# Four gather buffers instead of two, and two index tables made two batches of scatters earlier, in a graph network kernel

## The chip, the cores and the metric

One Trainium2 chip, one core of it. The metric is device time in microseconds (us) of one execution, the median of several runs. One further execution was taken with the hardware profiler; all rows below come from that one.

## What is computed

Four layers over a graph of 3125 nodes with 64 features and 103,125 directed edges, each layer with a LayerNorm and a ReLU in front and a residual behind. Only the last layer is touched here:

```python
z = jnp.concatenate([x_i, x_j, edge_attrs], axis=-1)      # x_i = h[src], x_j = h[dst], 32 edge features
h = jax.nn.sigmoid(z @ W_f + b_f) * jax.nn.softplus(z @ W_s + b_s)
message = jax.ops.segment_sum(h, source, num_segments=node_attrs.shape[0])
...
return node_attrs + normed
```

`z @ W` is split by the rows of `W`: a table P of `h` times the rows for the source node, a table Q of `h` times the rows for the destination node, and the 32 edge features times the rest. P stays on the chip; Q (3200 rows of 128 floats, 512 bytes each) is written to HBM as `table_q`, and each edge fetches the row of its destination node.

## The kernel before, in words

Engines run their own instruction streams and meet at semaphores; all waits are written out by hand. The whole kernel has two strands.

- **The dense strand** (PE, DVE, ACT): it builds an adjacency matrix of counts in SBUF (`adj`), then runs five rounds of aggregation and projection over it (lines 1129 to 1208). Line 700 is where DVE takes a projection out of PSUM; it runs 35 times and counts up `s_used`, which reaches 37 with the last (two more come from PE at the start). After the 35th, the memory of `adj` is free and is given to the views `M` of the last layer. Then the tables P and Q are made (lines 1210 to 1237, 754 to 774, 980 to 990).
- **The sorting strand** (POOL, with SP): 62 batches of 13 indirect DMAs, 806 in all, scatter the edge records (34 words: 32 features, source, destination) from their given order into `table_e` in HBM, sorted by source tile (`move`, lines 374 to 383, issued at 382). SP loads the records of a batch two batches ahead (lines 312 to 315). Each indirect DMA writes 128 rows.

When both strands are done the **edge stage** begins. `table_e` has 832 spans of 128 rows; every span holds edges of one tile of 128 source nodes. Rows that no edge went to hold the fill value, whose destination is row 0. Spans are taken four at a time, 208 groups, in this order:

- SP: `load` (335 to 338) fetches the records of a group into one of **four** payload slots `pay`. It waits for `s_tr` (the transposes of the group four back are done) and for `s_add` at `i*4 + (k+1)`, which is that the addition of the group four back is done; both semaphores start at 4.
- POOL: `gather` (407 to 414, issued at 412) waits for the payload and for `s_add`, then issues four indirect DMAs of 128 rows of `table_q` into one of **two** buffers `gq`, one DMA for each span. All 832 are written out one after the other, no loop.
- DVE: `source_rows` (790 to 799) makes one-hot rows of the source nodes from the payload; `add_rows` (801 to 807) adds the gathered rows to the sum in PSUM and counts up `s_add`; `softplus` and `message` (812 to 827) do the rest of the arithmetic.
- PE: transposes (1258, 1261), products with P and the edge weights (1274, 1277), scatter by a one-hot product (1288). ACT: copies, exp, log (994 to 1022).

The gather's second wait is one half of what the change touches. Before, `s_add` must be two groups behind the gather:

```python
pool.wait_ge(s_pay[k % 4], (i + k // 4) * 16 + 16)
pool.wait_ge(s_add, i * 4 + (k + 3))
```

The other half is what lies between the last scatter and the first gather in POOL's stream: two `iota` instructions (403, 404) that make the index tables `lane` and `span_no`. DVE waits for them (`s_io3`, line 775), makes `reached` from `span_no` (776), PE counts it over the tiles (1243), DVE turns the counts into the tile of each span (782, 783) and `lane` into PSUM (784), and clears `zeros` (787); PE then opens the PSUM accumulators (1248). Only behind that do the first group's one-hot rows (795, 798) and transposes run, because DVE and PE take their instructions in order. SP's first `load` waits until every scatter has landed (line 330).

Of the kernel before, what the change touches and what calls it, by code (L numbers as in the profile page):

```python
# [8 lines left out]
P = 128  # L9
# [34 lines left out]
PAYLOAD = EDGE_F + 2  # L44
BATCH = 13
BATCHES = COLS // BATCH
EARLY = 8
# [6 lines left out]
def gnn_program(nc, x, src_cols, dst_cols, dst_rows, src_lines, edges, e16, sage_wl, sage_bl, sage_wr, sage_we,  # L54
                sage_be, gcn_w, gcn_b, mean_wt, wf, bf_, ws, bs_, gamma, beta, out):
    f32, bf16, i32, i16 = mybir.dt.float32, mybir.dt.bfloat16, mybir.dt.int32, mybir.dt.int16
# [5 lines left out]
    with ExitStack() as ctx:  # L62
# [3 lines left out]
        def sem(name):  # L66
            return ctx.enter_context(nc.semaphore(name))
# [19 lines left out]
        def bank(b, n=512):  # L87
            return ps[:, 512 * b:512 * b + n]
# [48 lines left out]
                  for b in range(2))  # L137
# [2 lines left out]

        M = views(adj, [("p3", TILES * 3 * FEAT, bf16), 
                        ("lane", 2 * P, i16),
                        ("key", 4, i16), ("pay", 4 * 4 * PAYLOAD, f32), ("gq", 2 * 512, f32),
                        ("oh", 4 * 256, bf16), ("oht", 2 * 256, bf16), ("et", 4 * P, f32), ("w_edge", 2 * P, f32), ("wide", 2 * 512, f32),
                        ("ab", 2 * 512, f32), ("ln", 2 * 512, f32), ("gate", 2 * 256, f32), ("val", 2 * 256, f32),
                        ("hm", 2 * 256, f32),
# [77 lines left out]
        s_reach = sem("s_reach"); s_reached = sem("s_reached")  # L224
        s_wb0 = sem("s_wb0"); s_wb = sem("s_wb")

        s_pay = [sem(f"s_pay{b}") for b in range(4)]; s_g = [sem(f"s_g{b}") for b in range(2)]
        s_key = sem("s_key"); s_oh3 = sem("s_oh3"); s_tr = sem("s_tr"); s_ct = sem("s_ct"); s_z = sem("s_z"); s_add = sem("s_add")

        s_ab = sem("s_ab"); s_ex = sem("s_ex"); s_ln = sem("s_ln"); s_ga = sem("s_ga"); s_gt = sem("s_gt")  # L230
# [21 lines left out]
        def pair_of(name, b, n):  # L252
            return M[name][:, n * b:n * (b + 1)]
# [4 lines left out]
        def pay_of(slot):  # L258
            return pay(slot).rearrange("p (c w) -> p c w", c=4)

        def group_tiles(eng, i, k):

            _, tiles = nc.values_load_multi_w_load_instructions(M["tile_of"][0:1, ds(i * 16 + 4 * k, 4)], engines=(mybir.EngineType.PE,),
                                                                min_val=0, max_val=TILES - 1,
                                                                skip_runtime_bounds_check_because="a span's tile is a count of 1 to TILES tiles less one")
            return tiles
# [87 lines left out]
        @block.gpsimd  # L354
        def _(pool):
            g = nc.gpsimd
            g.iota(tmp_i[:], pattern=[[1, P]], base=0, channel_multiplier=-1)
            g.iota(S["win_i"][:, 0:WINDOWS], pattern=[[WIN, WINDOWS]], base=0, channel_multiplier=0)
            g.iota(S["win_i"][:, WINDOWS:2 * WINDOWS], pattern=[[WIN, WINDOWS]], base=WIN, channel_multiplier=0)
            g.iota(S["win_i"][:, 2 * WINDOWS:3 * WINDOWS], pattern=[[P, WINDOWS]], base=0, channel_multiplier=0)  # L360
            g.iota(pnum_i[:, 0:CPR], pattern=[[1, CPR]], base=1, channel_multiplier=CPR)
            g.iota(pnum_i[:, CPR:2 * CPR], pattern=[[-1, CPR]], base=CHUNKS, channel_multiplier=-CPR)
            g.iota(S["col_no"], pattern=[[1, COLS]], base=TABLE, channel_multiplier=0).then_inc(s_const, 1)
            g.iota(S["number"].rearrange("p (n c) -> p n c", c=BLOCK), pattern=[[1, P], [0, BLOCK]], base=0, channel_multiplier=0)
            g.iota(S["pair_no"], pattern=[[1, PAIRS]], base=1, channel_multiplier=0)
            g.iota(S["node_no"], pattern=[[P, TILES]], base=0, channel_multiplier=1)
            g.iota(S["edge_no"], pattern=[[1, 256]], base=1, channel_multiplier=0)
            g.iota(iota_at, pattern=[[1, P], [0, STILL]], base=0, channel_multiplier=0)
            g.iota(B["iota"], pattern=[[1, MOV]], base=0, channel_multiplier=0).then_inc(s_num, 1)

            pool.wait_ge(s_place, 1)
            pool.wait_ge(s_fill, 16)

            def move(lo, hi):
                for n in range(lo, hi):
                    b = n % 2
                    if BATCH * n == FIRST:
                        pool.wait_ge(s_place, 2)
                    pool.wait_ge(s_e32[b], 16 * (n // 2 + 1))
                    for c in range(BATCH):  # L380
                        at = edge_at[:, BATCH * n + c:BATCH * n + c + 1]
                        g.indirect_dma_start(out=table_e, out_offset=bass.IndirectOffsetOnAxis(ap=at, axis=0),  # L382
                                             in_=payload[:, b, c, :], in_offset=None).then_inc(s_moved[b], 16)

            move(0, EARLY)

            pool.wait_ge(s_lp, 1)
            pair_rows = dst_rows.rearrange("(r a) e -> r (a e)", a=2)
            for t in range(TILES):
                g.indirect_dma_start(out=W["rows"][:, 256 * t:256 * (t + 1)], out_offset=None, in_=pair_rows,  # L390
                                     in_offset=bass.IndirectOffsetOnAxis(ap=gat_i[:, t:t + 1], axis=0)
                                     ).then_inc(s_rows, 16)
            move(EARLY, EARLY + 4)

            pool.wait_ge(s_gat, 1)
            for t in range(TILES):
                g.indirect_dma_start(out=ecat[:, t, 0:EDGE_D], out_offset=None, in_=e16,
                                     in_offset=bass.IndirectOffsetOnAxis(ap=gat_e[:, t:t + 1], axis=0)
                                     ).then_inc(s_e16, 16)
            move(EARLY + 4, BATCHES)  # L400

            pool.wait_ge(s_used, LAYERS * GROUPS + 2)
            g.iota(M["lane"].rearrange("p (n c) -> p n c", c=4), pattern=[[1, P], [0, 4]], base=0, channel_multiplier=0)
            g.iota(M["span_no"], pattern=[[1, SPANS]], base=0, channel_multiplier=0).then_inc(s_io3, 1)
            pool.wait_ge(s_pq, 16 * GROUPS)

            def gather(i, k):
                pool.wait_ge(s_pay[k % 4], (i + k // 4) * 16 + 16)
                pool.wait_ge(s_add, i * 4 + (k + 3))
                for c in range(4):  # L410
                    at = pay_of(k % 4)[:, c, PAYLOAD - 1:PAYLOAD].bitcast(i32)
                    g.indirect_dma_start(out=pair_of("gq", k % 2, 512)[:, P * c:P * (c + 1)], out_offset=None,  # L412
                                         in_=table_q, in_offset=bass.IndirectOffsetOnAxis(ap=at, axis=0)
                                         ).then_inc(s_g[k % 2], 16)

            for n in range(FOURS):
                gather(n // 4, n % 4)

        @block.vector
        def _(v):  # L420
            dve = nc.vector
# [204 lines left out]
            for w in range(WINDOWS):  # L626
                b, more = w % 2, w + 1 < WINDOWS
# [173 lines left out]
            def add_rows(i, k):  # L801

                b = k % 2
                v.wait_ge(s_z, i * 4 + (k + 1))
                v.wait_ge(s_g[b], (i * 2 + k // 2) * 64 + 64)
                dve.tensor_tensor(bank(4 + 3 * b), bank(4 + 3 * b), pair_of("gq", b, 512),  # L806
                                  ALU.add).then_inc(s_add, 1)

            def by_chunk(name, b, n):
# [19 lines left out]
            source_rows(0, 0)  # L829
            source_rows(0, 1)  # L830
            add_rows(0, 0)
            with v.Fori(0, WHOLE) as i:
                for k in range(4):
                    source_rows(i, k + 2)
                    softplus(i, k)
                    add_rows(i, k + 1)
                    message(i, k)
            left = FOURS - 4 * WHOLE
            for k in range(left):
                if k + 2 < left:  # L840
                    source_rows(WHOLE, k + 2)
                softplus(WHOLE, k)
                if k + 1 < left:
                    add_rows(WHOLE, k + 1)
                message(WHOLE, k)
# [515 lines left out]
```

## Time and profile before

| what | value |
|---|---|
| median of 3 runs | 2264.31 us (2263.38 to 2265.33) |
| the profiled execution's own time | 2268.31 us |
| its span in the trace | 2266.5 us |
| first scatter to last scatter of POOL | 57.1 to 1169.1 us |
| first gather to last gather of POOL | 1173.7 to 2231.9 us |

The span is what the trace sees; the time of an execution is a little longer. Times in the rows count from the start of the span. In a row of the time line, the first two numbers are the start and the duration, "x1" is how many instructions were merged into the row, and in brackets stands how long the engine was idle before it and what it waited for; "issue" means nothing that the trace shows. A POOL row for an indirect DMA is the time in which POOL writes the DMA's descriptors; the transfer itself runs behind it.

### The profile page before, as it was taken

How to read it: one execution, taken by the hardware profiler on the slowest of the kernel's cores; microseconds unless marked ns; L12 is line 12 of the kernel's file. 1: busy time of each engine (PE TensorE's matmuls, PEld its weight loads, DVE VectorE, ACT ScalarE, POOL GpSimd, SP SyncE). 2: the span in 40 equal slices, each digit the busy share in tenths (PEclk: the TensorE clock that was granted, in tenths of full speed). 3: DMA queues.
4: the chain of work that ended last, by engine and by line, in shares of the span. 5: the costliest groups of instructions: out<-in, count | busy, mean ns of one | idle time of the engine just before them, and what ended most of it. 6: DMA issues, size and time to landing. Idle time of an engine off the chain costs nothing. (4 is left out here: it accounts for less than half of the span.)

```text
span 2266.5 us, 43810 instructions
## 1 busy us (share of the span) xinstructions
PE 1802.6 (80%) x11566; PEld 1350.6 (60%) x11567; DVE 1307.2 (58%) x3171; ACT 1281.3 (57%) x2327; POOL 1648.4 (73%) x1707
## 2 busy tenths in 40 slices
PE   1540388888886999999959888899889888888884
PEld 1540266666663555655547777677777777776773
DVE  8999699999993554112434444444444444444444
ACT  4110699999991000001127767677676776767763
POOL 1777777777777777777777777777777777777772
PEclk8555699999998999999857777867776777777875
DMA  9112101111111111111122222222222222222224
GB/s 298 30 26 72 26 15 31 27 27 31 27 27 40 31 27 30 27 27 30 27 59 65 68 64 66 64 66 67 64 67 64 67 66 65 66 65 66 66 65 38
DMA packets 199388, 121.81 MB, mean 54 GB/s; under 512 B 146943, under 2 KB 184687, under 8 KB 199284
## 3 DMA queue, kind: packets, MB, share of 16 engines
q0 software_dynamic: 54416, 72.15, 12.7%
q1 hardware_dynamic: 141652, 47.64, 9.6%
q10 hardware_dynamic: 3216, 0.82, 0.2%
q8 instruction: 43, 0.70, 0.1%
q14 instruction: 61, 0.50, 0.1%
HBM read 89.52 MB, written 30.95 MB: 53 GB/s over the span
## 5 line engine op out<-in xcount | busy, mean ns | idle before, releaser
L382 POOL DMA_INDIRECT table_e<-payload,edge_at x806 | 802.0, 995 | 293.9 <-issue 245.0
L412 POOL DMA_INDIRECT adj<-table_q,adj x832 | 786.6, 945 | 273.8 <-issue 263.9
L1088 PE MATMUL ps<-arena 128*128 128x416 bf16 (+1 forms) x1960 | 355.7, 337 | 180.7 <-DVE arena L608 111.8
L1274 PE MATMUL ps<-adj 68*128 68x256 f32 x832 | 374.2, 541 | 109.5 <-ACT adj L999 106.4
L1088 PEld LDWEIGHTS ps<-arena 128*128 128x128 bf16 x1960 | 256.2, 136 | 280.0 <-issue 220.6
L806 DVE TENSOR_TENSOR ps<-ps,adj 128x512 f32<-128x512 f32 x208 | 145.4, 699 | 341.6 <-DMA adj<-table_q,adj 332.2
L1277 PEld LDWEIGHTS ps<-adj 128*128 128x128 bf16 x2496 | 238.5, 124 | 102.1 <-issue 54.1
L1288 PEld LDWEIGHTS ps<-adj 128*128 128x128 f32 x1664 | 266.5, 242 | 37.8 <-issue 34.1
L1288 PE MATMUL ps<-adj 128*128 128x64 f32 x1664 | 273.9, 321 | 11.6 <-DVE adj L827 7.2
L1277 PE MATMUL ps<-adj 128*128 x2496 | 281.6, 267 | 0.0
L1274 PEld LDWEIGHTS ps<-adj 68*128 68x128 f32 x832 | 165.9, 247 | 133.8 <-ACT adj L999 90.3
L1006 ACT ACTIVATE adj<-ps 128x512 f32<-128x512 f32 x208 | 124.3, 597 | 201.6 <-DVE ps L806 201.2
L608 DVE TENSOR_SCALAR arena<-arena 128x800 bf16<-128x800 int16 x588 | 226.1, 424 | 1.5 <-issue 0.2
L817 DVE SCALAR_TENSOR_TENSOR adj<-ps,adj 128x256 f32<-128x256 f32 x208 | 88.3, 425 | 235.3 <-ACT adj L1010 233.0
L907 ACT ACTIVATE arena<-arena 128x800 bf16<-128x800 int16 x196 | 188.7, 963 | 17.2 <-PEq L1084 12.9
L1115 PE MATMUL ps<-adj,arena 128*128 128x512 bf16 (+1 forms) x875 | 178.4, 359 | 23.4 <-DVE arena L680 23.3
L1120 PE MATMUL ps<-adj,arena 128*65 128x512 bf16 (+1 forms) x875 | 175.6, 354 | 0.0
L910 ACT ACTIVATE arena<-arena 128x800 bf16<-128x800 bf16 x196 | 170.9, 872 | 6.2
L943 ACT COPY arena<-ps 128x512 f32<-128x512 f32 (+1 forms) x35 | 18.6, 532 | 257.6 <-PE ps L1120 257.6
L998 ACT COPY adj<-ps 128x512 bf16<-128x512 bf16 x208 | 120.9, 581 | 70.3 <-PE ps L1261 69.3
L1115 PEld LDWEIGHTS ps<-adj,arena 128*128 128x128 bf16 x875 | 78.9, 101 | 109.9 <-DVE arena L680 25.5
L1120 PEld LDWEIGHTS ps<-adj,arena 128*65 128x65 bf16 x875 | 88.8, 113 | 79.6 <-issue 2.5
(225 smaller groups left out, 2514.1 us busy)
## 6 DMA issues: line engine op xcount, KB each, us to landing
table_e<-arena SPq DMA_DIRECT2D x1, 14144.0 KB, 47.4
adj<-table_e SPq DMA_DIRECT2D x208, 68.0 KB
payload<-in_edges SPq DMA_DIRECT2D x62, 221.0 KB, 2.6
adj<-table_q,adj POOLq DMA_INDIRECT x832
table_e<-payload,edge_at POOLq DMA_INDIRECT x806, 2.2
table_q<-adj SPq DMA_DIRECT2D x6, 256.0 KB, 3.5
arena<-in_x ACTq DMA_DIRECT2D x1, 800.0 KB, 5.4
out_x<-arena SPq DMA_DIRECT2D x1, 448.0 KB
```

Source lines behind the costliest of these rows:

```text
L382: g.indirect_dma_start(out=table_e, out_offset=bass.IndirectOffsetOnAxis(ap=at, axis=0), in_=payload[:, b, c, :], in_offset=None).then_inc ...
L412: g.indirect_dma_start(out=pair_of("gq", k % 2, 512)[:, P * c:P * (c + 1)], out_offset=None, in_=table_q, in_offset=bass.IndirectOffsetOnA ...
L608: dve.tensor_scalar(oh_mv[:, k % RING, :], B["iota"], B["key_mv"][:, chunk_of(first, c)], None, ALU.is_equal).then_inc(s_oh, 1)
L806: dve.tensor_tensor(bank(4 + 3 * b), bank(4 + 3 * b), pair_of("gq", b, 512), ALU.add).then_inc(s_add, 1)
L907: a.activation(far[:, q, :], B["iota"], ACT.Abs, scale=-1.0, bias=B["key_mv"][:, chunk_of(first, c)]).then_inc(s_far, 1)
L910: a.activation(oh_mv[:, RING + 2 + q, :], far[:, q, :], ACT.Relu, scale=-1.0, bias=1.0).then_inc(s_aside, 1)
L1088: last = mm(adj_acc(b, h), low, oh_mv[:, slot, WIN * lo:WIN * hi], start=start, stop=stop)
L1115: mm(bank((GROUPS * l + g) % 2, cols(g)), y12[:, l % 2, k, :], A3[:, k, 512 * g:512 * g + cols(g)], start=(k == 0), stop=(k == TILES - 1))
L1120: last = mm(bank(2 + (GROUPS * l + g) % 2)[0:65, 0:cols(g)], y3[:, l % 2, k, 0:65], A3[:, k, 512 * g:512 * g + cols(g)], start=(k == 0), s ...
L1274: mm(bank(4 + 3 * b)[:, P * c:P * (c + 2)], pair_of("et", b, 2 * P)[0:2 * PAYLOAD, P * (c // 2):P * (c // 2 + 1)], w_edge, start=True, sto ...
L1277: last = mm(o, pair_of("oht", b, 512)[:, P * c:P * (c + 1)], M["p3"][:, ds(tiles[c] * (3 * P) + P * part, P)], start=False, stop=(c % 2 == ...
L1288: last = mm(ps[:, ds(tiles[c] * FEAT, FEAT)], pair_of("wide", b, 512)[:, P * c:P * (c + 1)], pair_of("hm", b, 256)[:, FEAT * c:FEAT * (c + ...
```

## The change

The buffer `gq` for gathered rows gets four places of 512 floats per partition instead of two, with a semaphore for each; the gather's wait on `s_add` goes from two groups back to four groups back; DVE's addition reads the place and the semaphore of `k % 4`. Apart from that, the wait for `s_used` and the two iotas move from behind the last batch of scatters to ahead of the last two batches.

```diff
-                        ("key", 4, i16), ("pay", 4 * 4 * PAYLOAD, f32), ("gq", 2 * 512, f32),
+                        ("key", 4, i16), ("pay", 4 * 4 * PAYLOAD, f32), ("gq", 4 * 512, f32),
...
-        s_pay = [sem(f"s_pay{b}") for b in range(4)]; s_g = [sem(f"s_g{b}") for b in range(2)]
+        s_pay = [sem(f"s_pay{b}") for b in range(4)]; s_g = [sem(f"s_g{b}") for b in range(4)]
...
-            move(EARLY + 4, BATCHES)
+            move(EARLY + 4, BATCHES - 2)
 
             pool.wait_ge(s_used, LAYERS * GROUPS + 2)
             g.iota(M["lane"].rearrange("p (n c) -> p n c", c=4), pattern=[[1, P], [0, 4]], base=0, channel_multiplier=0)
             g.iota(M["span_no"], pattern=[[1, SPANS]], base=0, channel_multiplier=0).then_inc(s_io3, 1)
+            move(BATCHES - 2, BATCHES)
             pool.wait_ge(s_pq, 16 * GROUPS)
 
             def gather(i, k):
                 pool.wait_ge(s_pay[k % 4], (i + k // 4) * 16 + 16)
-                pool.wait_ge(s_add, i * 4 + (k + 3))
+                pool.wait_ge(s_add, i * 4 + (k + 1))
                 for c in range(4):
                     at = pay_of(k % 4)[:, c, PAYLOAD - 1:PAYLOAD].bitcast(i32)
-                    g.indirect_dma_start(out=pair_of("gq", k % 2, 512)[:, P * c:P * (c + 1)], out_offset=None,
+                    g.indirect_dma_start(out=pair_of("gq", k % 4, 512)[:, P * c:P * (c + 1)], out_offset=None,
                                          in_=table_q, in_offset=bass.IndirectOffsetOnAxis(ap=at, axis=0)
-                                         ).then_inc(s_g[k % 2], 16)
+                                         ).then_inc(s_g[k % 4], 16)
...
-                v.wait_ge(s_g[b], (i * 2 + k // 2) * 64 + 64)
-                dve.tensor_tensor(bank(4 + 3 * b), bank(4 + 3 * b), pair_of("gq", b, 512),
+                v.wait_ge(s_g[k % 4], (i + k // 4) * 64 + 64)
+                dve.tensor_tensor(bank(4 + 3 * b), bank(4 + 3 * b), pair_of("gq", k % 4, 512),
```

## Rows read from the trace of the kernel before

**Rows 1.** The page: span, busy time of the engines, chain that ended last.
```profile
span 2266.5 us, 43810 instructions
PE 1802.6 (80%) x11566; PEld 1350.6 (60%) x11567; DVE 1307.2 (58%) x3171; ACT 1281.3 (57%) x2327; POOL 1648.4 (73%) x1707
POOL 32%; issue 13%; PE 1%; DVE 1%; DMA 1%; ACT 0%; POOLq 0%; DVEq 0%; ACTq 0%
```

**Rows 2.** Groups of instructions, POOL, 1205 to 2215 us.
```profile
L412 POOL DMA_INDIRECT adj<-table_q,adj x798 | 754.4, 945 | 256.0 <-issue 252.6 <-DVE ps L806 3.4
```

**Rows 3.** Time line, POOL, the four gathers at the head of a group that came late.
```profile
1187.35 0.94 POOL L412 DMA_INDIRECT adj<-table_q,adj  x1 [3.92 <-DVE ps L806]
...
1192.71 0.95 POOL L412 DMA_INDIRECT adj<-table_q,adj  x1 [0.68 <-DVE ps L806]
...
1198.05 0.95 POOL L412 DMA_INDIRECT adj<-table_q,adj  x1 [0.64 <-issue]
...
1203.59 0.95 POOL L412 DMA_INDIRECT adj<-table_q,adj  x1 [0.85 <-DVE ps L806]
```

**Rows 4.** Time line, POOL: first and last of seven pauses, and the last group's head.
```profile
1321.65 0.95 POOL L412 DMA_INDIRECT adj<-table_q,adj  x1 [2.10 <-issue]
...
2172.74 0.95 POOL L412 DMA_INDIRECT adj<-table_q,adj  x1 [2.04 <-issue]
...
2227.24 0.95 POOL L412 DMA_INDIRECT adj<-table_q,adj  x1 [1.05 <-DVE ps L806]
```

**Rows 5.** Time line, POOL, from the last scatter to the first gathers.
```profile
1168.19 0.96 POOL L382 DMA_INDIRECT table_e<-payload,edge_at  x1 [0.30 <-issue]
1169.16 1.60 POOL L403 IOTA adj<- 128x512 int16 x1
1170.73 0.82 POOL L404 IOTA adj<- 128x832 int32 x1
1173.68 0.98 POOL L412 DMA_INDIRECT adj<-table_q,adj  x1 [2.13 <-issue]
1174.96 0.96 POOL L412 DMA_INDIRECT adj<-table_q,adj  x1 [0.30 <-issue]
```

**Rows 6.** The first loads of the edge stage (time line, SP), and SP's waits.
```profile
1170.82 27.08 SPq L337 DMA_DIRECT2D adj<-table_e  x7
...
SPq L330 <- DMA table_e<-payload,edge_at: 27.3, 1, 27.3
```

**Rows 7.** DMA issues, 1100 to 1240 us: KB each, median us to landing.
```profile
table_e<-payload,edge_at POOLq DMA_INDIRECT x53, 2.1
...
payload<-in_edges SPq DMA_DIRECT2D x3, 221.0 KB, 2.7
```

**Rows 8.** Time line, POOL, 26 scatters before the end; DVE, the last L700.
```profile
1134.24 0.96 POOL L382 DMA_INDIRECT table_e<-payload,edge_at  x1 [0.30 <-issue]
...
1124.75 0.22 DVE L700 TENSOR_TENSOR arena<-ps,scale 128x64 f32<-128x64 f32 x1
```

**Rows 9.** Time line, DVE, 1154 to 1192 us: preparation and the first two additions.
```profile
1154.33 0.88 DVE L774 TENSOR_TENSOR adj<-adj 128x512 bf16<-128x512 f32 x2
1171.58 0.64 DVE L776 TENSOR_SCALAR adj<-adj 25x832 f32<-25x832 int32 x1 [16.37 <-POOL adj L404]
...
1178.88 0.16 DVE L795 TENSOR_TENSOR adj<-adj 128x4 int16<-128x4 int32 x1 [0.28 <-PEq L1249]
...
1185.90 0.70 DVE L806 TENSOR_TENSOR ps<-ps,adj 128x512 f32<-128x512 f32 x1 [5.87 <-PE ps L1277]
...
1191.27 0.70 DVE L806 TENSOR_TENSOR ps<-ps,adj 128x512 f32<-128x512 f32 x1 [1.05 <-PE ps L1277]
```

**Rows 10.** Time line, a late group's last gather (POOL) and its addition (DVE).
```profile
2205.24 0.95 POOL L412 DMA_INDIRECT adj<-table_q,adj  x1 [0.30 <-issue]
...
2207.86 0.70 DVE L806 TENSOR_TENSOR ps<-ps,adj 128x512 f32<-128x512 f32 x1 [1.60 <-DMA adj<-table_q,adj]
```

**Rows 11.** Time line, the last gather (POOL), the last two additions (DVE).
```profile
2230.99 0.95 POOL L412 DMA_INDIRECT adj<-table_q,adj  x1 [0.30 <-issue]
...
2232.20 0.70 DVE L806 TENSOR_TENSOR ps<-ps,adj 128x512 f32<-128x512 f32 x1 [2.97 <-DMA adj<-table_q,adj]
...
2240.27 0.70 DVE L806 TENSOR_TENSOR ps<-ps,adj 128x512 f32<-128x512 f32 x1 [4.63 <-DMA adj<-table_q,adj]
```

**Rows 12.** Time line, POOL, scatters beside DVE's work on P (first, second of five).
```profile
1146.89 1.34 POOL L382 DMA_INDIRECT table_e<-payload,edge_at  x1 [0.30 <-issue]
1148.54 1.50 POOL L382 DMA_INDIRECT table_e<-payload,edge_at  x1 [0.30 <-issue]
```

## The prediction

> **What bounds the kernel now.** I read the page first. POOL is not the busiest engine by the sum, PE is, but the chain that ended last is POOL and "issue", 45% of the span together, with all others at 1% or less [rows 1]. So the second question is what POOL does between its instructions. The view of groups answers it for the edge stage: 798 gathers of 945 ns each, with 256.0 us idle between them, 252.6 us of which waits on nothing visible [rows 2]. That is 0.945 + 0.32 = 1.27 us a gather, and the usual spacing on the time line is 1.25 us. POOL issues one gather behind the other with a fixed step; a group of four costs 5.0 us, whatever PE, DVE and ACT do. The reader should see that only 3.4 us in this stretch are waits for the addition of line 806, the wait that the change loosens.
>
> Third, I listed on the time line every gather whose step was over 1.30 us. There are twelve. Four are at the heads of groups 2 to 5 [rows 3], seven are pauses of 2.01 to 2.22 us, 112 gathers apart, and one is the head of the last group [rows 4]. Taking 0.30 us as the normal gap, the four cost 3.62 + 0.38 + 0.34 + 0.55 = 4.89 us, the seven 12.7 us, the last 0.75 us. Check: first to last gather is 2230.99 - 1173.68 = 1057.3 us [rows 5, 11], and 831 steps of 1.25 us are 1038.8; the difference, 18.5, is 4.9 + 12.7 + 0.75 but for rounding. So this is the whole stock from which two more buffers could pay.
>
> **The first part: four buffers.** Why there is hardly a wait in the steady state: the last gather of a group ends at 2206.19, its addition starts at 2207.86 and is done at 2208.56 [rows 10]. The gather that needs this addition stands one group (5.0 us) further back than the next one, at 2211.5. Two buffers leave 2.9 us of slack, so a deeper queue gains nothing there. At the start it does. The first addition ends at 1186.60, because the preparation behind the iotas runs until 1178.9 and the first one-hot rows, transposes and products come behind it [rows 9]; group 2 was due 3.6 us before it got going. With the wait four groups back, groups 2 and 3 need no addition of this stage at all, and group 4 needs the first one: 15 us later than group 1 begins. Removed: **4.89 us**.
>
> The head of the last group is another matter. Its gathers are issued by 2231.94, yet the last addition can start only at 2240.27, 8.3 us behind, where the ordinary distance is 1.67 us [rows 10, 11]. The last groups' transfers queue; the addition before it started at 2232.20, after the last group had begun to issue. The transfers set the end, not the issue. I count nothing for the 0.75 us; the bounds are 0 and 0.75 us of gain.
>
> The pauses stay. Each falls between the first and second gather of a group, where no wait stands, so buffers can't remove them.
>
> **The second part: the iotas go ahead of 26 scatters.** Those are two batches of 13; the 26th scatter from the end starts at 1134.24 [rows 8]. The wait for `s_used` moves with them: the last L700 ends at 1124.97, so POOL finds it met with 9.3 us to spare, and nothing is paid for it. The iotas take from 1169.16 to 1171.55, **2.39 us** [rows 5]. POOL has no idle time ahead of its last scatter in which to hide that, so the 26 scatters come 2.39 us later.
>
> Before, the iotas were free. They ran while the last scatter was landing: it ended at 1169.15, SP's wait for all scatters ended with the load at 1170.82, and the first gather started at 1173.68, 2.86 us behind that load [rows 5, 6]. The iotas' end at 1171.55 was not the last of these. Last scatter to first gather is 4.53 us, and neither landing (2.1 us for a scatter, 2.7 us for a load of a similar kind [rows 7]) is touched by the change. So the first gather goes from 1173.68 to 1176.07: a loss of 2.39 us.
>
> Its bounds: if the payload came sooner than the first gather shows (2.1 us after the load, the shortest landing in [rows 7], and 0.30 us of issue), the old first gather was held 0.5 us by something else and the loss is 1.9 us. If POOL needs the 2.13 us seen behind the iotas [rows 5] to go from an iota to a DMA, and not to wait for data, the loss is 2.39 + 2.13 - 0.30 = 4.2 us. I take 2.39, because load plus landing explain the gap without such a cost.
>
> What the early iotas buy: DVE is through with P at 1155.2 and waited 16.4 us for them [rows 9]. Its preparation now starts there and takes 7.3 us until the first one-hot rows could begin (1171.58 to 1178.88), so it is done at 1162.5, ahead of the first payload. From then on, by old distances: payload at about 1175.8, one-hot rows to first addition 1185.90 - 1178.88 = 7.0 us [rows 9], so it starts at 1182.8 and ends at 1183.5. That is 3.1 us sooner than before, but POOL would hardly notice: with four buffers it needs this addition only at group 4, which is due at 1176.07 + 20 = 1196.1. Without the early tables the first addition would end at 1186.6, still in time. The two parts overlap; the second removes a wait that the first has removed already, and its 2.39 us is paid all the same.
>
> SP's load of the reused payload slot for group 4 waits for the same addition: 1183.5 plus 2.86 us is 1186.4, 9.7 us before its gather. PE takes 5.37 us a group at first (1185.90 to 1191.27) against POOL's 5.0, which eats 0.37 us of that a group; the late heads of [rows 3] end after group 5, so PE gains on POOL again from there.
>
> **The sum.** -4.89 + 2.39 - 0 = **-2.5 us**. The profiled execution took 2268.31 us, 4.0 us above the median of 2264.31; a fixed number of microseconds is carried over to the median: 2261.8 us. With the bounds, the gain lies between 0.7 us (loss of 4.2) and 3.7 us (loss of 1.9, tail 0.75). About 0.2%, 4.5 us, is what a measurement of this kernel can tell from no change; the forecast is below that.
>
> **Against the change, a rule.** DVE's work on P slows POOL here: five scatters from 1146.89 on took up to 1.50 us instead of 0.96, 2.3 us in all [rows 12]. The change puts DVE's preparation beside scatters too, about 3.6 us of it. But in the old order that preparation ran beside gathers, and the second gather took 0.96 us [rows 5]; so I add nothing. If the preparation slowed the scatters as the work on P does, by up to the same 2.3 us, the sum would be -0.2 us. The Trainium skill (GPSIMD Engine Reference, 1. Specifications) says that GpSimd shares SBUF interfaces with VectorE and that the two contend when VectorE runs in a two-port performance mode or with two inputs in SBUF. The slow scatters beside DVE's two-input work agree with it; whether the preparation falls under it, the new trace will show.
>
> **The rivals.**
> - *The wait moves to the payload slots* (chance 0.07). Those are still four, and the load's own wait is the same count as the gather's new one. If the load came late, the 4.89 us would stay and only the 2.39 us of the iotas be added: 2266.7 us, slower. It decides where the first addition plus a load comes later than 1196.1; the rows put it at 1186.4. This is also the case in which the change does not do what it says.
> - *DVE's preparation slows the scatters* (0.07): -0.2 us, 2264.1 us, as worked out above.
> - *The `s_used` wait binds* (0.04). Every us that the last L700 ends after 1134.2 is added to the end. It would take over 9.3 us of delay to begin, and some 16 us to come out 4.5 us slower, 2268.8 us; nothing in the dense strand is moved.
> - *The seven pauses hang on the two buffers* (0.08): they are a whole number of groups apart, 28. Without them -2.5 - 12.7 = -15.2 us, 2249.1 us. Against it: they come behind a group's first gather, not ahead of it.
>
> **How the numbers follow.** The forecast's own case has 0.74: 2264.31 less 3.7 to 0.7 us, plus 1.0 us either way for the spread of the runs shown (2263.38 to 2265.33), gives 2259.6 to 2264.6. With the second rival the range goes to 2265.1 at the top, and holds 0.81. Faster by over 0.2%: the pauses, 0.08, and 0.04 for the favourable edge of the forecast, 0.12. Slower: the `s_used` case and a little of the first rival, 0.05. The rest, 0.83, is no difference that can be told.
>
> **What would show it.** Right: the iotas at 1134.2, L776 at about 1155.2, the first gather at 1176.1, no step over 1.30 us at the heads of groups 2 to 5, seven pauses as before, the last gather at 2230.99 + 2.39 - 4.89 - 0.75 = 2227.7, and the last addition at 2237.8 with the transfers again behind the issue. Wrong in the start: a gap ahead of group 4 that ends with a load, or scatters of 1.5 us after 1155. Wrong in the iotas: a gap of 2 us behind them, or a first gather less than 2 us later. Wrong in the tail: a last addition that moves with the last gather.

## The result, and the profile after

The changed kernel takes 2248.78 us (median of four runs, 2248.61 to 2250.62) where the kernel before takes 2264.82 us beside it: a ratio of 0.9934, 95% interval 0.9922 to 0.9946. That is 16.0 us less, where 2.5 us were forecast. The profiled execution took 2248.67 us, its span 2246.9 us.

The page of the changed kernel: span, busy times, the chain that ended last, POOL's group of gathers.

```profile
span 2246.9 us, 43810 instructions
PE 1795.3 (80%) x11566; PEld 1345.7 (60%) x11567; DVE 1307.1 (58%) x3171; ACT 1282.2 (57%) x2327; POOL 1645.0 (73%) x1707
POOL 33%; issue 12%; DMA 1%; DVE 1%; PE 1%; ACT 0%; POOLq 0%; DVEq 0%; ACTq 0%
L413 POOL DMA_INDIRECT adj<-table_q,adj x832 | 785.1, 944 | 257.7 <-issue 254.3
```

The instruction counts are those of [rows 1] and the busy times within 0.5% of them; POOL with its issue is still the chain. What went is idle time of POOL. The view of groups over the same 1205 to 2215 us as in [rows 2] shows 808 gathers in place of 798, with 246.3 us idle in place of 256.0:

```profile
L413 POOL DMA_INDIRECT adj<-table_q,adj x808 | 762.4, 944 | 246.3 <-issue 242.9 <-DVE ps L807 3.4
```

The time line of POOL says where. (Lines from 405 on stand one further down than before.) In turn: the iotas and the scatter behind them; the last scatter and the first gather; the end of group 1 and the head of group 2; the three gathers around the place of the first pause, the 112th to 114th; the last gather.

```profile
1132.45 0.95 POOL L382 DMA_INDIRECT table_e<-payload,edge_at  x1 [0.30 <-issue]
1133.41 1.60 POOL L403 IOTA adj<- 128x512 int16 x1
1134.98 0.82 POOL L404 IOTA adj<- 128x832 int32 x1
1135.97 0.98 POOL L382 DMA_INDIRECT table_e<-payload,edge_at  x1 [0.17 <-issue]
...
1169.07 0.95 POOL L382 DMA_INDIRECT table_e<-payload,edge_at  x1 [0.30 <-issue]
1174.45 0.97 POOL L413 DMA_INDIRECT adj<-table_q,adj  x1 [4.42 <-issue]
...
1183.23 0.95 POOL L413 DMA_INDIRECT adj<-table_q,adj  x1 [0.30 <-issue]
1184.48 0.95 POOL L413 DMA_INDIRECT adj<-table_q,adj  x1 [0.30 <-issue]
...
1313.05 0.94 POOL L413 DMA_INDIRECT adj<-table_q,adj  x1 [0.30 <-issue]
1314.30 0.94 POOL L413 DMA_INDIRECT adj<-table_q,adj  x1 [0.30 <-issue]
1315.54 0.94 POOL L413 DMA_INDIRECT adj<-table_q,adj  x1 [0.30 <-issue]
...
2211.84 0.94 POOL L413 DMA_INDIRECT adj<-table_q,adj  x1 [0.30 <-issue]
```

Group 2 starts on time, where [rows 3] has 3.92 us; and the 114th gather, ahead of which [rows 4] has 2.10 us, has its 0.30. No step from gather to gather in the whole stage is over 1.30 us: all seven pauses are gone, the last group's late head too. First to last gather takes 2211.84 - 1174.45 = 1037.4 us, against 1057.3 [rows 5, 11]. The 19.9 us less are the 4.89 of the late heads, the 12.7 of the pauses, the 0.75 of the last head, and a usual step that is shorter by under 0.002 us, 831 times. The first gather comes 0.77 us later, the stretch behind the last one is 0.45 us shorter: 19.6 us for the profiled pair (the execution of before was 3.5 us above the 2264.82), 16.0 for the medians.

### The profile page after: what moved, and what is told of

Its sections match the earlier page's. It is cut to its first block and busy times, and to the rows that moved or that the text cites. A ratio compares the mean times of both kernels' runs of the same rounds, so it can differ in the third digit from the quotient of the medians.

```text
span 2246.9 us, 43810 instructions
## 1 busy us (share of the span) xinstructions
PE 1795.3 (80%) x11566; PEld 1345.7 (60%) x11567; DVE 1307.1 (58%) x3171; ACT 1282.2 (57%) x2327; POOL 1645.0 (73%) x1707
## 5 line engine op out<-in xcount | busy, mean ns | idle before, releaser
L382 POOL DMA_INDIRECT table_e<-payload,edge_at x806 | 799.5, 992 | 294.2 <-issue 245.0
## 6 DMA issues: line engine op xcount, KB each, us to landing
table_q<-adj SPq DMA_DIRECT2D x6, 256.0 KB, 3.3
```

## The experiments

The kernel before ran beside each; its medians were 2263.05 us (e1 to e4), 2264.17 (e5 to e8), 2264.9 (e9 to e12) and 2264.14 (e13 to e15). "Pauses" are steps like those of [rows 4]. In `pool.wait_ge(s_add, i * 4 + (k + n))`, n = 3 is the wait two groups back, 2 three back, 1 four back and 4 one back. POOL's queue (POOLq in the rows, the sequencer in the expectations) is what takes POOL's instructions in order and meets its waits; its lead is how long before a group's first gather it passes that group's wait.

### Which part of the change

**e1: the changed kernel with the iotas behind the last scatter again.**

```diff
-            move(EARLY + 4, BATCHES - 2)
+            move(EARLY + 4, BATCHES)
...
-            move(BATCHES - 2, BATCHES)
```

> The changed kernel with the two iotas back behind the last scatter; only the four buffers and the loosened wait are left of the change. Theory 'lead' (POOL's sequencer is stuck for some 6.7 us once every 26 to 28 groups in both kernels, and POOL stands still only where the sequencer is less than that ahead of it: 3.0 us before, 12.9 us after): no pause of 2 us, sequencer 12 to 13 us ahead, no late heads; first gather at 1173.7 as before, so 4.9 + 12.7 + 1.4 us (the step is 1.248 instead of 1.250 us in the changed kernel's trace) = 19 us under the kernel before, 2245 to 2247 us, 1 to 3 us under the changed kernel. Rival 'placement' (the early iotas took the pauses away): seven pauses stay, 2264.8 - 4.9 = about 2260 us.

Measured: 2247.11 us, ratio 0.9927 (0.9913 to 0.994). No pause, no late head. The first part of the change has the whole gain.

**e2: the kernel before with the iotas moved**, the same edit the other way round.

> The kernel before with only the iotas moved ahead of the last two batches of scatters, still two buffers. Theory 'lead': seven pauses of about 2 us stay, sequencer 3 us ahead; the late heads of groups 2 to 5 go, since the first addition is done by 1183, and the first gather is later by 0.8 to 2.4 us; so 2.5 to 4 us under the kernel before, 2261 to 2262.5 us. Rival 'placement': the pauses go, about 2249 us.

Measured: 2260.95 us, ratio 0.999 (0.9981 to 0.9999). The late heads of groups 2 to 5 are gone; the seven pauses stay, 2.03 to 2.21 us each. So the iotas' move alone brings about what I forecast for the whole.

**e3 and e4: the changed kernel with the wait two, and three groups back.** In the first part there are still three edits: two more buffers, two more semaphores, and the longer wait. I had seen that POOL's queue passes the gather's wait 3.0 us before the group begins in the kernel before and 12.9 us in the changed one (medians), and that in both, seven times, some 6.7 us pass between two such waits in place of 5.0. The rows of POOL's queue at that wait in the kernel before, 1314 to 1324 us, around the first pause (two passages, with the start of the first and of the last):

```profile
L409 POOLq EVENT_SEMAPHORE  x2: 17/17/17, 1315.5 to 1322.4; - x2
```

6.9 us from the wait of group 28 to that of group 29. So my theory was that in the changed kernel the pauses are still there, hidden by the longer lead. The edit of e3; in e4 it is `k + 2`:

```diff
-                pool.wait_ge(s_add, i * 4 + (k + 1))
+                pool.wait_ge(s_add, i * 4 + (k + 3))
```

> The changed kernel with four buffers and four semaphores, but the gather waits for the addition two groups back, as before. Theory 'lead': the sequencer is 3.0 us ahead again, seven pauses of about 2 us come back, 28 groups apart, and the time is that of the iotas alone, 2261 to 2262.5 us. Rival 'buffers' (it is the reuse of a destination or of its semaphore after two groups that costs, not the wait): no pauses, about 2249 us.

> The changed kernel, the gather waits for the addition three groups back. Theory 'lead': the sequencer is 8 us ahead, more than the 5 to 6.7 us for which it is stuck, so POOL shows no pause; time as the changed kernel, 2248 to 2250 us; the sequencer's own late waits (6.6 us instead of 5.0 between two) are still there. If the lead has to be over 10 us, pauses of 1 us or less remain, 2250 to 2256 us. Rival 'buffers': no pauses either.

Measured: e3 2248.27 us, ratio 0.9933 (0.9918 to 0.9948), with a lead of 3.0 us; e4 2248.67 us, 0.9938 (0.9923 to 0.9954), with 8.0 us. No pause in either, and no such stretch of the queue either. The theory of the lead falls: with the old wait and the old lead the pauses are gone all the same. The longer wait gives nothing that the medians can tell. It does keep the last group's head on time, which in e3 is late again (a step of 1.93 us), but that is worth nothing at the end: the last addition starts 27.6 us after the first gather of group 204 in e3, 27.7 us in e4.

### Buffers or semaphores

**e5: the kernel before with four semaphores**, and nothing else. **e6: the changed kernel with two semaphores and the old wait.**

```diff
-        s_pay = [sem(f"s_pay{b}") for b in range(4)]; s_g = [sem(f"s_g{b}") for b in range(2)]
+        s_pay = [sem(f"s_pay{b}") for b in range(4)]; s_g = [sem(f"s_g{b}") for b in range(4)]
...
-                                         ).then_inc(s_g[k % 2], 16)
+                                         ).then_inc(s_g[k % 4], 16)
...
-                v.wait_ge(s_g[b], (i * 2 + k // 2) * 64 + 64)
+                v.wait_ge(s_g[k % 4], (i + k // 4) * 64 + 64)
```

> The kernel before with one edit: the gathers count on four semaphores by turns instead of two; the buffers stay two, the wait two groups back, the index tables behind the last scatter. Theory A (the seven pauses come where a group's gathers count again on the semaphore on whose last count the wait hangs): no pause, about 1.8 us each less, and the late heads stay: 2250 to 2252 us. Theory B (they come where the gathers write again the buffer that was just read): all seven pauses stay, within 1.5 us of the kernel before.

> The changed kernel's four buffers and its early index tables, with two semaphores and the wait two groups back. Theory A (the semaphore): the seven pauses are back, 2260 to 2262 us, as with the index tables moved alone. Theory B (the buffer): no pause, 2247 to 2249 us.

Measured: e5 2250.74 us, ratio 0.9941 (0.9925 to 0.9958); e6 2261.64 us, 0.9989 (0.998 to 0.9999). The time line of POOL in e5: the late head of group 2, which alone of the four is left, and the place of the first pause (the third of the lower rows is the 114th gather).

```profile
1186.30 0.94 POOL L412 DMA_INDIRECT adj<-table_q,adj  x1 [3.96 <-DVE ps L806]
...
1314.89 0.94 POOL L412 DMA_INDIRECT adj<-table_q,adj  x1 [0.30 <-issue]
1316.14 0.94 POOL L412 DMA_INDIRECT adj<-table_q,adj  x1 [0.30 <-issue]
1317.38 0.94 POOL L412 DMA_INDIRECT adj<-table_q,adj  x1 [0.30 <-issue]
```

The same place in e6, with four buffers:

```profile
1312.74 0.94 POOL L413 DMA_INDIRECT adj<-table_q,adj  x1 [0.30 <-issue]
1315.71 0.94 POOL L413 DMA_INDIRECT adj<-table_q,adj  x1 [2.04 <-issue]
```

It is the crossed pair that decides: four semaphores on two buffers have no pause, two semaphores on four buffers have all seven. The same shows in the group of gathers over the same 980 us, 1215 to 2195, here of the kernel before, of e5 and of e6:

```profile
L412 POOL DMA_INDIRECT adj<-table_q,adj x774 | 731.8, 945 | 248.6 <-issue 245.9 <-DVE ps L806 2.7
```

```profile
L412 POOL DMA_INDIRECT adj<-table_q,adj x786 | 741.7, 944 | 239.6 <-issue 239.0 <-DVE ps L806 0.6
```

```profile
L413 POOL DMA_INDIRECT adj<-table_q,adj x776 | 732.2, 944 | 249.0 <-issue 248.1 <-DVE ps L807 0.9
```

With four semaphores 10 to 12 gathers more fit into the stretch, at 1.25 us each: about the 12.7 us. Every kernel with two semaphores and full gathers shows 773 to 776 there (e15, with its other order of waits, aside), every one with more shows 785 or 786.

**e9: the changed kernel without its buffers and its wait**: e5's edit and e2's together.

> The changed kernel without its buffers: two buffers and the wait two groups back as in the kernel before, with the four semaphores and the early index tables. If the whole gain is the semaphores' (some 13 us) and the index tables' (some 2 us): 2247.5 to 2250 us, no pause, the same as the changed kernel. If the buffers give something of their own beside that: 2251 us or more.

Measured: 2251.45 us, ratio 0.9941 (0.9924 to 0.9958), above the first range and at the foot of the second; no pause. Its profiled execution had a span of 2247.6 us against 2246.9, and one late step, 0.95 us ahead of the last group. The two ratios are 0.0007 apart (1.6 us), with intervals 0.0024 and 0.0034 wide: the medians can't tell nothing from a few us. By the two profiled executions the buffers and the longer wait give 0.7 us. So the semaphores have by far the most of the gain; that the buffers give nothing at all isn't shown.

### What it is about the semaphores

**e7: the kernel before, waiting for the logarithm of the group two back**, so that a semaphore rests longer before its next use. **e8: five fulfilled waits more in each group**, so that more instructions pass POOL's queue.

```diff
-                pool.wait_ge(s_add, i * 4 + (k + 3))
+                if 4 * i + k >= 2:
+                    pool.wait_ge(s_ln, i * 4 + (k - 1))
```

```diff
                 pool.wait_ge(s_add, i * 4 + (k + 3))
+                for _ in range(5):
+                    pool.wait_ge(s_pq, 16 * GROUPS)
```

> The kernel before, with the gathers of a group waiting for the logarithm of the group two back, which follows its addition, in place of the addition. Theory C (the pause needs the reuse to follow closely on the last completion, and a microsecond or two more is enough): the sequencer no longer stands, the late heads grow somewhat, 2250 to 2254 us. Theory D (what matters is how many groups back the reuse is, not how soon it comes): seven pauses stay and are longer by what the wait takes of the lead of 3 us, 2263 to 2275 us.

> The kernel before, with five waits more in each group of gathers on POOL, all of them long fulfilled. Theory E (the pauses come with every so many instructions on POOL's queue): with nearly twice the instructions in a group they come twice as often, some 14 groups apart, 10 to 14 us slower. Theory F (they come with every so many gathers): still 28 groups apart, within 2 us of the kernel before.

Measured: e7 2269.81 us, ratio 1.0023 (1.0013 to 1.0033): seven pauses, 28 groups apart, of 2.04 to 2.20 us; the rest is later heads (6.84 us ahead of group 2). They are there, but no longer than before, so D is right in one half only; C falls. e8 2263.8 us, ratio 1.0 (0.999 to 1.001), the pauses still 28 groups apart. By the trace the five waits come to two rows of POOL's queue more in a group (three in place of one, beside the four gathers), not to nearly twice the instructions; counted by instructions the pauses would then be 20 groups apart. So it isn't instructions that are counted.

**e10: the kernel before with a semaphore for each of the four gathers of a group**, by turns of two groups. **e13: three semaphores**, A, B, A, C.

```diff
-        s_pay = [sem(f"s_pay{b}") for b in range(4)]; s_g = [sem(f"s_g{b}") for b in range(2)]
+        s_pay = [sem(f"s_pay{b}") for b in range(4)]; s_g = [[sem(f"s_g{b}{c}") for c in range(4)] for b in range(2)]
...
-                                         ).then_inc(s_g[k % 2], 16)
+                                         ).then_inc(s_g[k % 2][c], 16)
```

```diff
-                                         ).then_inc(s_g[k % 2], 16)
+                                         ).then_inc(s_g[(0, 1, 0, 2)[k % 4]], 16)
```

(DVE's waits follow: four of 16 in e10, the semaphore and the count of the group in e13.)

> The kernel before, with eight semaphores instead of two, one for each of the four gathers of a group, by turns of two groups: each is still used again two groups later, which is as far back as the wait goes. Theory A (the distance between a semaphore's uses must be longer than the wait's): the seven pauses stay, 2262 to 2266 us. Theory G (the number of semaphores, or how much is counted on one, decides): the pauses go or come a quarter as often, 2250 to 2255 us.

> The kernel before with three semaphores: the groups count on A, B, A, C by turns, so that A is used again two groups later and B and C four. Theory H (a pause needs that, when a group starts, every semaphore but the group's own has gathers under way; with three there is always one at rest): no pause, 2250 to 2253 us. Theory A (a semaphore used again as soon as the wait allows makes the pause; A is such a one in half of the groups): pauses remain, at groups of even number, 2257 to 2265 us.

Measured: e10 2252.85 us, ratio 0.9949 (0.9932 to 0.9966); e13 2250.62 us, 0.9941 (0.9924 to 0.9958). No pause in either. Their gathers over 1215 to 2195 us, e10 and then e13:

```profile
L412 POOL DMA_INDIRECT adj<-table_q,adj x786 | 741.6, 943 | 239.5 <-issue 223.7 <-DVE ps L807 15.8
```

```profile
L412 POOL DMA_INDIRECT adj<-table_q,adj x785 | 740.8, 944 | 239.3 <-issue 238.1 <-DVE ps L806 1.2
```

In both, semaphores are used again exactly two groups later, as far back as the wait goes; theory A falls twice.

**e15: the kernel before with the wait one group back**, so that nothing is under way when a group starts. **e14: e1 with sixteen semaphores**, one for each gather of four groups.

```diff
-                pool.wait_ge(s_add, i * 4 + (k + 3))
+                pool.wait_ge(s_add, i * 4 + (k + 4))
```

```diff
-        s_pay = [sem(f"s_pay{b}") for b in range(4)]; s_g = [sem(f"s_g{b}") for b in range(4)]
+        s_pay = [sem(f"s_pay{b}") for b in range(4)]; s_g = [[sem(f"s_g{b}{c}") for c in range(4)] for b in range(4)]
```

> The kernel before with the wait for the addition of the group just before, so that no gather is under way when a group starts; two semaphores. Much slower, 2600 to 2900 us, as landing and addition are now in line with the gathers. Theory H: no step inside a group is longer than 1.3 us. If two semaphores always bring the pauses: a step of 3 us inside a group some every 28 to 29 groups.

> Four buffers, the wait four groups back, the index tables behind the last scatter, and a semaphore for each of the four gathers of each of the four groups. The time stays at 2245 to 2249 us in any case, as the sequencer is 13 us ahead and POOL never stands. Theory H: the sequencer's waits pass every 5 us, without the seven stretches of 6.6 us. If the semaphores' distance of four groups against the wait four back is what matters: the seven stretches stay, 26 groups apart.

Measured in e15: 2829.72 us (one run). The time line of POOL at group 28; the first row is the group's head, which waits for the addition, the second its next gather:

```profile
1395.07 0.94 POOL L412 DMA_INDIRECT adj<-table_q,adj  x1 [3.02 <-DVE ps L806]
1398.25 0.94 POOL L412 DMA_INDIRECT adj<-table_q,adj  x1 [2.23 <-issue]
```

Seven such pauses of 2.23 us, 28 groups apart as ever, though the wait leaves no gather in flight when a group starts. Theory H falls. In time the groups are now 7.7 us apart, so the pauses keep to the number of gathers, not to the clock.

e14 took 2247.97 us (one run). Here the rows to read are those of POOL's queue at the gather's wait, in the changed kernel from 1300 to 1309 us and in e14 from 1299 to 1307 us (two passages in each, first and last start):

```profile
L410 POOLq EVENT_SEMAPHORE  x2: 17/17/17, 1301.3 to 1307.9; - x2
```

```profile
L409 POOLq EVENT_SEMAPHORE  x2: 17/17/17, 1300.2 to 1305.2; - x2
```

In the changed kernel the queue needs 6.6 us from the wait of group 28 to the next, and so at every 26th group; POOL doesn't notice, as the queue is some 13 us ahead of it. In e14 the passages are 5.0 us apart, and none of the seven stretches is left.

**e11: the kernel before with gathers of 64 rows**; the rows 64 to 127 of each span are left out, so its time isn't that of the whole work.

```diff
-                    at = pay_of(k % 4)[:, c, PAYLOAD - 1:PAYLOAD].bitcast(i32)
-                    g.indirect_dma_start(out=pair_of("gq", k % 2, 512)[:, P * c:P * (c + 1)], out_offset=None,
+                    at = pay_of(k % 4)[0:64, c, PAYLOAD - 1:PAYLOAD].bitcast(i32)
+                    g.indirect_dma_start(out=pair_of("gq", k % 2, 512)[0:64, P * c:P * (c + 1)], out_offset=None,
```

> The kernel before, with gathers of the first 64 rows of each span; the other 64 rows are left out. If the pauses come by the rows that the gathers have asked for: 56 groups apart, three of them. If they come by the number of gathers: 28 groups apart, seven. The time says nothing here, as a gather of half the rows has another price.

Measured: 2217.3 us (one run). Six pauses, 31 groups apart (124 gathers, where full gathers have 112), each of 1.07 to 1.22 us. The first:

```profile
1332.68 0.91 POOL L412 DMA_INDIRECT adj<-table_q,adj  x1 [0.30 <-issue]
1334.70 0.89 POOL L412 DMA_INDIRECT adj<-table_q,adj  x1 [1.11 <-issue]
```

Neither expectation holds. Half the rows halve the pause beyond the normal gap (1.8 to 0.8 us) but move it by a tenth only.

### The end of the kernel

**e12: e1, with the fill rows of a span asking for eight node rows by turns.** The forecast held that the last group's addition is set by slow transfers. By the inputs, the last 13 of 832 spans hold no edge, so all their rows fetch row 0 of the table.

```diff
+            for r in range(1, FILL):
+                dve.memset(fill[:, r, EDGE_F + 1:EDGE_F + 2], 256 * r)
             dve.memset(fill[:, :, EDGE_F:EDGE_F + 1], PAD).then_inc(s_fs, 1)
```

> The changed kernel with the index tables behind the last scatter, and with the rows that fill up a span asking for eight different node rows in place of row 0. If the last groups' transfers are slow because every row of the last 13 spans, which hold no edge, asks for the same row of the table: their additions come about as far behind their gathers as the others, and the end comes 4 to 7 us sooner, 2240 to 2244 us. If it is anything else: 2246 to 2249 us.

Measured: 2241.23 us, ratio 0.9894 (0.9878 to 0.9911), the fastest here. The last two additions in the changed kernel, whose last gather starts at 2211.84:

```profile
2214.26 0.70 DVE L807 TENSOR_TENSOR ps<-ps,adj 128x512 f32<-128x512 f32 x1 [3.33 <-DMA adj<-table_q,adj]
2220.61 0.70 DVE L807 TENSOR_TENSOR ps<-ps,adj 128x512 f32<-128x512 f32 x1 [2.91 <-DMA adj<-table_q,adj]
```

and in e12, POOL's last gather and DVE's last two additions:

```profile
2210.54 0.94 POOL L412 DMA_INDIRECT adj<-table_q,adj  x1 [0.30 <-issue]
...
2208.23 0.70 DVE L808 TENSOR_TENSOR ps<-ps,adj 128x512 f32<-128x512 f32 x1 [1.63 <-DMA adj<-table_q,adj]
2213.13 0.70 DVE L808 TENSOR_TENSOR ps<-ps,adj 128x512 f32<-128x512 f32 x1 [1.46 <-DMA adj<-table_q,adj]
```

The last addition comes 2.6 us behind the last gather instead of 8.8, and the additions are 4.9 us apart instead of 6.4: it was the one row that all asked for.

## Why the prediction was wrong

- **The step that failed** is "The pauses stay. Each falls between the first and second gather of a group, where no wait stands, so buffers can't remove them." Its last clause held: buffers don't remove them (e6). But the first part of the change has three edits, and I costed two of them, the buffers and the wait; the two more semaphores stand in the diff and have no term in the sum. They alone are worth 13.4 us (2264.17 to 2250.74 in e5), the 12.7 us that I had measured and written off. That no wait stands at that place was no reason either: the queue is held between two of its waits (1315.5 to 1322.4 us above), so it can be held at a gather itself. I had noted what spoke against my view, that the pauses are a whole number of groups apart, and gave it 0.08.
- **The rival of that name** came out at 2249.1 us against 2248.78, with the right sum and the wrong reason: it is not the two buffers on which the pauses hang. That it meets the median to 0.3 us is luck in part, as the profiled pair, where its terms can be read, differs by 19.6 us.
- **The late heads**, 4.89 us, go as forecast, and the two parts overlap as forecast: the first part removes them without the second (e1), the second without the first (e2).
- **The iotas' price** was 2.39 us. The step around them is 1135.97 - 1132.45 = 3.52 us instead of 1.26, so 2.26. From the last scatter to the first gather it takes 5.38 us, before 5.49 [rows 5], so the iotas cost nothing in their old place; and behind the moved iotas the next scatter follows after 0.17 us, so the upper bound of 4.2 us is out. That the first gather is only 0.77 us later, under 2 us, which I had named as a sign of wrong iotas, is mainly the scatters' doing: their 806 busy times add up to 799.5 us here, to 802.0 before, and to 798.0 to 801.1 in the other runs. With the first part there, the second buys nothing and costs this; e1 without it is 1.7 us below the changed kernel by the medians, too little for the intervals to tell.
- **The start** went as forecast otherwise. DVE's rows: the work behind the iotas, the first one-hot rows, the first addition.

```profile
1155.94 0.63 DVE L777 TENSOR_SCALAR adj<-adj 25x832 f32<-25x832 int32 x1
...
1173.71 0.16 DVE L796 TENSOR_TENSOR adj<-adj 128x4 int16<-128x4 int32 x1 [10.75 <-DMA adj<-table_e]
...
1181.62 0.70 DVE L807 TENSOR_TENSOR ps<-ps,adj 128x512 f32<-128x512 f32 x1 [6.40 <-DMA adj<-table_q,adj]
```

  Forecast were 1155.2, the first payload, and 1182.8. No head waits for a payload, and the iotas start 0.01 us behind the scatter ahead of them, so the wait for `s_used` costs nothing: those two rivals are out.
- **DVE's preparation beside scatters** is out as well. POOL's rows: slow scatters stand beside the work on P, as in [rows 12]; the one beside line 777 takes 1.06 us, the next 0.95.

```profile
1151.21 1.43 POOL L382 DMA_INDIRECT table_e<-payload,edge_at  x1 [0.30 <-issue]
1152.95 1.50 POOL L382 DMA_INDIRECT table_e<-payload,edge_at  x1 [0.30 <-issue]
1154.75 1.29 POOL L382 DMA_INDIRECT table_e<-payload,edge_at  x1 [0.30 <-issue]
1156.35 1.06 POOL L382 DMA_INDIRECT table_e<-payload,edge_at  x1 [0.30 <-issue]
1157.72 0.95 POOL L382 DMA_INDIRECT table_e<-payload,edge_at  x1 [0.30 <-issue]
```

  The Trainium skill (GPSIMD Engine Reference, 1. Specifications) names a two-port performance mode and two inputs in SBUF as what makes VectorE and GpSimd contend. The slow ones stand beside DVE's two-input work, so the trace agrees with it in part: two scatters beside the same work (1148.68 and 1149.95) take 0.96 us.
- **The tail** was counted at nothing. In the profiled pair the last addition did move with the last gather (8.8 us behind it, before 9.3 [rows 11], forecast 10.1), which I had named as the sign of a wrong tail. The other runs say that this was the execution of before: its last two additions stand 8.07 us apart [rows 11], in every other kernel with full gathers and the old fill rows 6.35 to 7.02 us (e15 aside), and e3 beside e4 shows that a last head 0.7 us late costs nothing. e12 shows that transfers set the end, as argued.

## What to carry to other kernels

Take a diff apart by resources, semaphores among them, and give each a term; then cross them in two runs (the new one of A with the old one of B, and the reverse), which told buffers from semaphores here when four runs on whole parts had not. A pause that comes at regular counts and waits for nothing visible is a stock that any edit to that queue may release: bound it by its whole size, not by zero. If a queue of indirect DMAs shows such pauses, a third or fourth semaphore to count on is the cheap thing to try.

## What the runs showed of the hardware

- POOL loses 1.7 to 1.9 us after every 112 gathers of 128 rows when these count on two semaphores by turns: seven times in 832, whether the wait goes one group back or two, with two buffers or four. With three, four, eight or sixteen semaphores POOL shows no pause. With four and the wait four groups back the queue is held as well, every 104 gathers, unseen because of its lead (the changed kernel, e1, e12); with four and the wait two or three back it isn't. Two semaphores by turns aren't enough by themselves: the 806 scatters count on two as well, 13 on each by turns, and none but the first has over 0.32 us idle ahead of it; whether their queue is held unseen, no row tells.
- **Why stays open.** It is not the buffers (e6), the lead alone (e3; two semaphores with a longer lead were not run), the number of instructions (e8), the distance of reuse alone (e10, e13) nor whether another semaphore is at rest (e15). No rule that I tried covers both the pauses with nothing in flight in e15 and the unseen stretches with four semaphores. Something that fills up with every gather and is emptied in one go when it is full would explain the counting; that is argued, not shown. The semaphore events of the traces give one order of events for it: in all 42 pauses of full gathers (the kernel before, e2, e6, e7, e8, e15) the gather that ends the pause starts 0.4 to 0.8 us after the gather ahead of it has landed, where an ordinary gather starts before that. This fits e7 and e15, where the pause is no longer although the lead is only 1.1 and 0.7 us. In e11 the gather starts 0.2 to 0.3 us before that landing, so it is no rule. The Trainium skill (DMA: Bandwidth & Descriptors, The descriptor swizzle) counts nine write descriptors per engine, eight of data and one of completion, for a transfer of 1 MiB to 128 partitions. An estimate from it, with four of data for 64 rows, is nine to five, so pauses some 200 gathers apart in e11 if these descriptors were what fills it; measured are 124, so by that rule the trace does not agree.
- Gathers that all ask for one row are slow: the last additions stand 6.4 us apart, with the fill rows spread over eight rows 4.9 (e12), and the kernel ends 5.9 us sooner than e1 by the medians, 7.5 us by the two ratios to the kernel before (0.9894 and 0.9927).
